# Two-layer attention kernel: four weight sums made on VectorE instead of GpSimd, splits of the second layer's weights moved by a slot, bias summed in the projection's bank

**Profiler page.** How to read it: one execution, slowest core, us unless ns; L and a number is a source line. 1 busy time by engine, 2 the same in 40 slices (tenths; PEclk the granted TensorE clock), 3 DMA queues, 4 the chain that set the end, 5 groups by cost and what they waited for, 6 DMA issues and landing times.

```text
span 1821.0 us, 58307 instructions
## 1 busy us (share of the span) xinstructions
PE 1766.7 (97%) x25572; PEld 1500.9 (82%) x25572; DVE 1506.6 (83%) x1965; ACT 889.0 (49%) x1689; POOL 838.5 (46%) x776
## 2 busy tenths in 40 slices
PE   7999999999999999999998799999999999999996
PEld 6788888888888888888776688888888888888885
DVE  4888888888888888888776688888888888888887
ACT  5455444445544445445454354554454554554542
POOL 2454554445554455552126345544545544545511
PEclk9999999999999999999998899999999999999998
DMA  9132312222212222212333122112222212222111
GB/s 220 37 83 72 77 43 65 66 60 67 65 41 61 65 60 71 60 44 73 102 77 94 36 60 60 53 48 66 66 66 60 57 45 65 66 65 59 44 47 42
DMA packets 124524, 118.63 MB, mean 65 GB/s; under 512 B 8816, under 2 KB 88688, under 8 KB 124272
## 3 DMA queue, kind: packets, MB, share of 16 engines
q1 hardware_dynamic: 123632, 113.85, 25.0%
q10 hardware_dynamic: 640, 1.05, 0.3%
HBM read 81.31 MB, written 33.55 MB: 63 GB/s over the span
## 4 chain that ended last, share of the span: by engine, by line
PE 93%; POOL 2%; DVE 2%; ACT 1%; issue 1%; DMA 0%; SPq 0%; POOLq 0%; DVEq 0%; ACTq 0%
PE acc L553 34%; PE acc L612 19%; PE acc L695 12%; PE acc L700 6%; PE att L657 6%; PE att L644 5%; PE att L674 5%; PE acc L582 4%; POOL x_lo L1284 1%; PE att L612 1%; ACT probsT L910 1%; POOL w_raw L1267 0%; ACT v_rows L905 0%; DMA x_in<-in_x 0%; POOL w_sum L1261 0%
## 5 line engine op out<-in xcount | busy, mean ns | idle before, releaser
L553 PE MATMUL acc<-x_hi,wqk_hi 128*128 128x256 f32 x1568 | 486.1, 310 | 18.1 <-ACT partial L891 17.9
L553 PE MATMUL acc<-x_lo,wqk_hi 128*128 128x256 f32 x1568 | 443.1, 283 | 0.0
L553 PE MATMUL acc<-x_hi,wqk_lo 128*128 128x256 f32 x1568 | 441.9, 282 | 0.0
L1249 POOL TENSOR_TENSOR var_eps<-mean_var,epsilon 128x1 f32<-128x1 f32 x128 | 24.5, 192 | 867.6 <-DVE mean_var L1115 867.6
L891 ACT ACTIVATE partial<-acc,bias_qkv 128x256 f32<-128x256 f32 x336 | 159.0, 473 | 416.4 <-PE acc L553 416.3
L553 PEld LDWEIGHTS acc<-x_hi,wqk_hi 128*128 128x128 f32 x1568 | 296.7, 189 | 44.7 <-issue 18.8
L553 PEld LDWEIGHTS acc<-x_lo,wqk_hi 128*128 128x128 f32 x1568 | 298.0, 190 | 0.0
L553 PEld LDWEIGHTS acc<-x_hi,wqk_lo 128*128 128x128 f32 x1568 | 296.3, 189 | 0.0
L910 ACT ACTIVATE probsT<-att 128x1024 f32<-128x1024 f32 x123 | 126.5, 1028 | 307.1 <-PE att L657 307.1
L1083 DVE TENSOR_TENSOR probs<-probs,row_max 128x1024 f32<-128x1024 f32 x128 | 204.7, 1599 | 4.4
L695 PE MATMUL acc<-wvp_hi,yT_hi 128*128 128x512 f32 x512 | 203.9, 398 | 1.4 <-ACT yT_hi L921 1.4
(11 more groups left out here) (97 smaller groups left out, 3299.0 us busy)
## 6 DMA issues: line engine op xcount, KB each, us to landing
x_res<-in_x SPq DMA_DIRECT2D x64, 256.0 KB, 2.7
hidden<-x_res SPq DMA_DIRECT2D x64, 256.0 KB, 2.1
x_in<-hidden SPq DMA_DIRECT2D x64, 256.0 KB, 5.1
x_res<-hidden SPq DMA_DIRECT2D x64, 256.0 KB, 2.7
out<-x_res SPq DMA_DIRECT2D x64, 256.0 KB, 2.1
x_in<-in_x SPq DMA_DIRECT2D x60, 256.0 KB, 5.3
w_raw<-in_L_gnn_Wqkv SPq DMA_DIRECT2D x96, 64.0 KB, 2.0
w_raw<-in_L_gnn_Wqkv SPq DMA_DIRECT2D x16, 128.0 KB, 6.0
```

Of the source, the lines that this page charges most:

```text
L553: last = nc.tensor.matmul(bank, w[:, e, kk, P * j:P * (j + 1)], xs[:, e, kk, :], start=(e in (A11, A12, S3) and kk == 0 and i == 0), stop= ...
```

**Timings so far.**

- median of 3 runs: 1821.03 us (1820.71 to 1822.75)
- profiled execution: 1822.81 us, its span in the trace 1821.0 us
- TensorE busy: 1766.7 us, 97%
- VectorE busy: 1506.6 us, 83%
- ScalarE busy: 889.0 us, 49%
- GpSimd busy: 838.5 us, 46%
- granted TensorE clock, mean: 0.991
- chain that ended last: PE 93%, POOL 2%, DVE 2%, ACT 1%, issue 1%

**Task.**

```python
def _gnn_ref(x, Wqkv, bqkv, Wproj, bproj, adj):      # the same for both layers
    b, n, e = x.shape                                # 128, 64, 512
    h, dh = (16, 32)
    qkv = (x @ Wqkv + bqkv).reshape(b, n, 3, h, dh)
    qkv = jnp.transpose(qkv, (2, 0, 3, 1, 4))
    q, k, v = (qkv[0], qkv[1], qkv[2])
    mask = adj + jnp.eye(n, dtype=adj.dtype) > 0
    scores = jnp.einsum('bhnd,bhmd->bhnm', q, k) * (1.0 / jnp.sqrt(dh))
    scores = jnp.where(mask[None, None], scores, jnp.finfo(scores.dtype).min)
    attn = jax.nn.softmax(scores, axis=-1)
    y = jnp.einsum('bhnm,bhmd->bhnd', attn, v)
    y = jnp.transpose(y, (0, 2, 1, 3)).reshape(b, n, e)
    return y @ Wproj + bproj

x = _layernorm(x + _gnn_ref(x, *layer0, adj), axis=-1)
x = _layernorm(x + _gnn_ref(x, *layer1, adj), axis=-1)
```

**Modification.** Of six weight sums that GpSimd makes in the slots of the SUMS table, four are made by VectorE with the same four operations: three at the end of its slots (0, 2), (0, 3) and (16, 2), ahead of the residual, and one in the middle of slot (16, 3). Those of slots (17, 0) and (17, 1) stay on GpSimd. At the end of layer 0 the plain splits of layer 1's weights are made in slots (14, 0), (14, 1) and two in (15, 1), where they were in (14, 1), (14, 2), (15, 1) and (15, 2); the loads and the split of its value weights move with them, and the transposes of stage 15 go into slot (15, 2). The mixed bias is formed a slot earlier, in `acc[:, 3, :]` instead of `acc[:, 2, :]`, ahead of the projection. The arithmetic stays the same.

```diff
--- before.py
+++ after.py
@@ -112,20 +112,25 @@
 LATE = {(0, 0): (0, 0, SUMMED), (0, 1): (0, 1, SUMMED), (0, 2): (0, 2, SUMMED), (1, 0): (0, 3, SUMMED),
-        (STAGES - 2, 1): (1, 0, PLAIN), (STAGES - 2, 2): (1, 1, PLAIN),
-        (STAGES - 1, 1): (1, 2, PLAIN), (STAGES - 1, 2): (1, 3, PLAIN),
+        (STAGES - 2, 0): (1, 0, PLAIN), (STAGES - 2, 1): (1, 1, PLAIN),
+        (STAGES - 1, 1): (1, 2, PLAIN),
         (STAGES, 2): (1, 0, SUMMED), (STAGES, 3): (1, 1, SUMMED),
         (STAGES + 1, 0): (1, 2, SUMMED), (STAGES + 1, 1): (1, 3, SUMMED)}
-LOW_AT_ONCE = (STAGES - 1, 1), (STAGES - 1, 2)
-
-SUMS = {(0, 2): (0, 2), (0, 3): (0, 3), (STAGES, 2): (1, 0), (STAGES, 3): (1, 1), (STAGES + 1, 0): (1, 2),
-        (STAGES + 1, 1): (1, 3)}
-
-MIX_SLOT = (2, 2)
+LOW_AT_ONCE = ((STAGES - 1, 1),)
+LAST_PLAIN = (STAGES - 1, 1), (1, 3, PLAIN)
+
+
+SUMS = {(STAGES + 1, 0): (1, 2), (STAGES + 1, 1): (1, 3)}
+DVE_SUMS_LAST = {(0, 2): (0, 2), (0, 3): (0, 3), (STAGES, 2): (1, 0)}
+DVE_SUMS_WITHIN = {(STAGES, 3): (1, 1)}
+
+MIX_SLOT = (2, 1)
 def transposed(k, p):
+    if k == STAGES - 1:
+        return (0, 1, 2, 3) if p == 2 else ()
     return ((0, 1), (2, 3))[p] if k < LAST - 1 and p < 2 else ()
@@ -451,19 +456,14 @@
                         for j in range(2):
                             load_pair(1, j)
-                    if (k, p) == (STAGES - 2, 3):
+                    if (k, p) == (STAGES - 2, 2):
                         sp.wait_ge(w_lo_done, w_count(1, 0, A22))
                         load_second_v(0)
-                    if (k, p) == (STAGES - 1, 0):
+                    if (k, p) == (STAGES - 2, 3):
                         sp.wait_ge(w_lo_done, w_count(1, 1, A22))
                         load_second_v(1)
-                    if (k, p) == (STAGES - 1, 1):
-                        for j in (2, 3):
-
-                            sp.wait_ge(vw_lo_done, j + 1)
-                            load_pair(1, j)
                     if k == STAGES - 1 and p >= 2:
                         sp.wait_ge(w_lo_done, w_count(1, p, A22))
@@ -500,6 +500,11 @@
                         sp.wait_ge(normed_done, n + p - 1)
                         store(int(n + p - 2 >= LAYER_PAIRS), n + p - 2, (p + 2) % 4)
+                    if (k, p) == (STAGES - 1, 0):
+                        for j in (2, 3):
+
+                            sp.wait_ge(vw_lo_done, j + 1)
+                            load_pair(1, j)
             for k in range(2 * STAGES):
                 stage(k)
@@ -603,9 +608,6 @@
                 if half == 0 and v >= PAIRS:
                     pe.wait_ge(v_saved, v)
-                if half == 0 and v == PAIRS * (MIX_SLOT[0] + 1) + MIX_SLOT[1] + 1:
-
-                    pe.wait_ge(bias_out_done, 2)
                 bank = first_v_bank(v) if v < PAIRS else acc[:, 2, :]
                 for kk in range(2):
                     for i, (xs, w) in enumerate(((x_hi, wvp_hi), (x_lo, wvp_hi), (x_hi, wvp_lo))):
@@ -690,6 +692,9 @@
                 pe.wait_ge(side_done, chained(min(pair + 6, ALL_PAIRS)))
+                if pair == PAIRS * MIX_SLOT[0] + MIX_SLOT[1] - 1:
+
+                    pe.wait_ge(bias_out_done, 2)
                 for blk in range(BLK):
                     for i, w in enumerate((wvp_hi, wvp_lo)):
                         nc.tensor.matmul(acc[:, 3, :], yT_hi[:, blk, :], w[:, blk, E:2 * E],
@@ -753,6 +758,10 @@
                         product(r, e)
                     values(group + within[0], 0)
                     transpose_probs(pair - 1, k)
+                    if (k, p) == MIX_SLOT:
+
+                        pe.wait_ge(side_done, chained(r) + 1)
+                        mix_bias(1, acc[:, 3, :])
                     product(r, S1)
                     values(group + within[0], 1)
                     attend(pair - 1, k)
@@ -766,10 +775,6 @@
                     attend(pair - 1, k)
                     product(r, S4)
                     product(r, A22)
-                if (k, p) == MIX_SLOT:
-
-                    pe.wait_ge(v_saved, group + p + 1)
-                    mix_bias(1, acc[:, 2, :])
                 if pair > 0:
                     project(pair - 1)
                 for t in behind:
@@ -966,6 +971,8 @@
                     split_next(p == 3, B11)
                     save_chain(r, 1)
                     split_next(p == 3, B21, T2)
+                for half in LATE_V.get((k, p), ()):
+                    split_v(1, half)
                 if pair > 0:
                     save_probsT(pair - 1, k)
                 if seven:
@@ -986,8 +993,8 @@
                     split_next(p == 3, B21)
                 if drained(k):
                     exponentials(pair)
-                for half in LATE_V.get((k, p), ()):
-                    split_v(1, half)
+                if (k, p) in LATE and (k, p) in LOW_AT_ONCE:
+                    split_pair(*LATE[k, p])
                 for t in within + behind:
                     save_values(group + t)
                 if seven:
@@ -995,8 +1002,10 @@
                 if eight:
                     split_next(p == 2, T2, T3)
                     split_next(p == 3, B12, B22)
-                if (k, p) in LATE:
+                if (k, p) in LATE and (k, p) not in LOW_AT_ONCE:
                     split_pair(*LATE[k, p])
+                if (k, p) == LAST_PLAIN[0]:
+                    split_pair(*LAST_PLAIN[1])
             for k in range(2 * STAGES):
                 for p in range(PAIRS):
@@ -1120,6 +1129,27 @@
                 dve.wait_ge(rstd_done, pair + 1)
                 nc.vector.tensor_scalar(x_res[:, q, :], x_res[:, q, :], mean_var[:, pair % 2, 0:1],
                                         rstd[:, pair % 2:pair % 2 + 1], ALU.subtract, ALU.mult).then_inc(normed_done, 1)
+
+            def sum_pair(layer, j):
+
+                index = BLK * layer + j
+                a11, a12, a21, a22 = (raw_block(False, j, m, kh) for m in range(2) for kh in range(2))
+                dve.wait_ge(pair_raw_loaded[j % 2], pair_raw_count(layer, j, SUMMED))
+
+                dve.wait_ge(w_sum_done, 4 * index)
+                if index >= 2:
+
+                    dve.wait_ge(w_lo_done, w_count((index - 2) // BLK, (index - 2) % BLK, S1))
+                nc.vector.tensor_tensor(w_sum[:, j % 2], a21, a22, ALU.add).then_inc(w_sum_done, 1)
+
+                dve.wait_ge(w_sum_done, 4 * index + 1)
+                nc.vector.tensor_tensor(a21, a11, a21, ALU.subtract).then_inc(w_sum_done, 1)
+
+                dve.wait_ge(w_sum_done, 4 * index + 2)
+                nc.vector.tensor_tensor(a11, w_sum[:, j % 2], a11, ALU.subtract).then_inc(w_sum_done, 1)
+
+                dve.wait_ge(w_sum_done, 4 * index + 3)
+                nc.vector.tensor_tensor(a12, a12, a11, ALU.subtract).then_inc(w_sum_done, 1)
             def mix_bias(layer, kts):
@@ -1184,6 +1214,14 @@
                 in_front = divmod(pair - 1, PAIRS)
                 if in_front in LATE and in_front not in LOW_AT_ONCE:
                     split_pair(*LATE[in_front])
+                if in_front == LAST_PLAIN[0]:
+                    split_pair(*LAST_PLAIN[1])
+                if (k, p) in DVE_SUMS_WITHIN:
+                    sum_pair(*DVE_SUMS_WITHIN[k, p])
+                for half in LATE_V.get((k, p), ()):
+                    split_v(1, half)
+                if (k, p) == MIX_SLOT:
+                    finish_bias(1, acc[:, 3, :])
                 if seven:
                     add_diff(r, 1)
                 filled = r is not None and within
@@ -1197,17 +1235,15 @@
                 if seven:
                     add_diff(r, 0)
-                for half in LATE_V.get((k, p), ()):
-                    split_v(1, half)
+                if (k, p) in DVE_SUMS_LAST:
+                    sum_pair(*DVE_SUMS_LAST[k, p])
                 if (k, p) in LOW_AT_ONCE:
                     split_pair(*LATE[k, p])
                 if transposed(k, p):
                     transpose_x(k + 2, transposed(k, p))
-                if k == MIX_SLOT[0] and p < 2:
+                if (k, p) in ((1, 3), (2, 0)):
                     dve.wait_ge(mixed_raw_loaded, 16)
-                    mix_bias(1, (2 * p, 2 * p + 1))
-                if (k, p) == MIX_SLOT:
-                    finish_bias(1, acc[:, 2, :])
+                    mix_bias(1, (0, 1) if k == 1 else (2, 3))
                 if pair > 0:
                     residual(pair - 1)
@@ -1255,6 +1291,9 @@
                 index = BLK * layer + j
                 a11, a12, a21, a22 = (raw_block(False, j, m, kh) for m in range(2) for kh in range(2))
                 pool.wait_ge(pair_raw_loaded[j % 2], pair_raw_count(layer, j, SUMMED))
+
+                if index:
+                    pool.wait_ge(w_sum_done, 4 * index)
                 if index >= 2:
                     pool.wait_ge(w_lo_done, w_count((index - 2) // BLK, (index - 2) % BLK, S1))
```

**After the run.** The kernel needs nearly the same time, 0.31% less.

The changed kernel takes 1815.61 us, median of 8 runs (1814.64 to 1816.96), against 1821.07 us (1820.23 to 1822.84) before: ratio 0.9969, 95% interval 0.9959 to 0.9978. It is faster by 5.5 us, clear of noise, and not by the 14 us that were forecast.

The account below looks back on a forecast made before the run. TensorE, busy 97% of the span, bounds the kernel, so only its waits can be won: 9.5 + 1.7 + 1.4 + 1.3 + 1.0 = 14.9 us, 1806 us; with 1 us kept back 1807 us, range 1803 to 1812.

Parts of the forecast that it names:

- VectorE's lateness in stage 0: Stage 0, where two sums move to VectorE: it may be late somewhere; 1 us kept back from the gain.
- no wait of TensorE lies in stage 0: Stage 0: two sums but no TensorE wait lie there, said beside the 1 us kept back.
- The sums of layer 1: Start of layer 1: TensorE's first chain-bank wait, 7.03 us, and the lower clock behind it both go, 9.5 us.
- The sum in slot (16, 2): Slot (16, 2): ScalarE no longer holds for this sum, which gives about 1 us more.
- The two waits that were to stay: Start of layer 1: sums of (17, 0) and (17, 1) stay on GpSimd, so 10.9 of 17.9 us waiting stays.
- The moved splits and transposes: They take away TensorE's waits for low parts of weights, 1.7 us, and for VectorE's scores, 1.4 us.
- The bias in the projection's bank: The projection's bank takes away TensorE's wait for the saved values, 1.3 us.
- the way to a slower kernel: Slots (0, 2), (0, 3), (16, 2), (16, 3): sums awaiting loads delay residual and scores 4 us or more each; 1826 us; slower 0.02.

**Why the prediction was wrong in size, and near in layer 1.**

The prediction was a gain of 14 us, 1807 us with a range of 1803 to 1812. The kernel takes 1815.6 us, a gain of 5.5 us. The direction was right; the term that failed is VectorE's lateness in stage 0, for which 1 us was kept back and which cost 6.6 us. The reading behind it, that no wait of TensorE lies in stage 0, was wrong too: the trace of before has one of 1.3 us in slot (0, 3), for ScalarE's copy of the transposed probabilities behind GpSimd's weight sum. (Slot (k, p) is one of the four parts of stage k; stages 0 to 15 are layer 0, 16 to 31 layer 1.)

**The main cause of the missing gain: the weight sums of slots (0, 2) and (0, 3), while GpSimd works.** The change gains in layer 1 and at the end of layer 0 and gives 6.6 us back in stage 0. With these two sums alone put back on GpSimd, the kernel takes 1808.98 us, 6.6 us less than the 1815.61 us with the change, and the traces say the same: between slots (0, 1) and (1, 0) the changed kernel falls 6.2 us behind, and with the two sums back 0.0 us.

**What the loss is made of.** A sum's operation takes 0.42 us on VectorE when GpSimd is idle, as in slots (16, 2) and (16, 3), and 1.37 to 1.51 us while GpSimd makes low parts of the inputs, as in slot (0, 3). There four operations took 5.7 us instead of 1.7, the residual behind them came late, and TensorE stood 3.73 us for it. After this wait the clock was at its lower level, 1.2 GHz (granted 0.50 from 109 to 113 us):

```profile
108.56 4.18 PE acc L558 x18
...
123.46 1.63 PE acc L558 x12
```

These are rows of the chain that ended last, after: 0.23 us for a matmul right behind the wait, 0.14 us a slot later, so 18 matmuls lost about 1.7 us (18 times 0.232 less 0.136). The six matmuls of the values behind them took 1.68 us instead of 1.40. The wait and the clock together are 5.7 of the 6.2 us; the delay that the first sum left, 0.4 us, is most of the rest. With GpSimd's four operations beside the second sum cut to 8 of 256 columns (the rest of those low parts is left out), VectorE's work and order unchanged, the four operations took 1.7 us, the wait was gone, and the kernel took 1810.61 us, 5.0 us less. So it is not the sums' own 1.7 us, nor their place, but the two engines at once. The first sum, in slot (0, 2), was stretched in both (1.50 and 1.40 us for its first two operations beside GpSimd, 0.43 us for the others), and with the second at full speed the kernel was only 0.4 us behind in slot (1, 0). Whether the second sum alone would have cost as much was not tried.

The Trainium skill, page "SBUF — State Buffer", section "Who interferes with whom", says that a VectorE instruction with two inputs in SBUF contends with a GpSimd instruction that reads SBUF, and that the ports which the two share are an exclusive lock. The trace agrees: both inputs of the sums lie in SBUF, and the four operations went at the pace of GpSimd's four beside them, 5.7 us against 6.52. The other side is in the trace too: VectorE's low part of `yT`, with one input in PSUM, took 0.69 us at 99.99 us, in the middle of GpSimd's work, and 0.63 us at 85.44 us beside an idle GpSimd.

**The sums of layer 1 were sized nearly right, somewhat too high.** With the sum on VectorE, TensorE no longer waits for the chain bank at the start of slot (17, 0). The 7.03 us of waiting and the lower clock behind it were put at 9.5 us. Against the trace of before they gave 9.8, but that execution was 1.7 us longer than the median; with only the splits moved, the same 7.03 us wait cost 8.6 us in the trace, as the clock came back sooner behind it (1.73 us for the values' six matmuls instead of 2.56). The sum in slot (16, 2) was put at 1 us and gave 1.1. With only these two sums moved, the kernel gains 9.0 us (1812.00 us), where 10.5 were forecast for them. The trace shows why nothing was stretched: in these slots GpSimd was waiting 3.50 and 5.20 us for ScalarE's high parts when VectorE made the sums.

**The two waits that were to stay, stayed.** The sums of slots (17, 0) and (17, 1) are still on GpSimd, behind the statistics of the slot before, and TensorE waits 5.4 us twice, 10.8 us in all, as before (5.41 and 5.42).

**The moved splits and transposes were sized rightly.** They were to take away 1.7 and 1.4 us of waits. The changed kernel's trace gains 3.3 us in stage 15, and with this part of the change alone the kernel gains 3.6 us (1817.37 us).

**The bias in the projection's bank gave nothing.** It was to take away the wait of 1.3 us for the saved values. That wait went, but two of the four mixing steps moved into slot (1, 3), where GpSimd makes low parts. They took 1.18 and 1.65 us, where before, in slot (2, 0), they took 0.45 and 0.75 us, and TensorE waited 1.31 us for the residual behind them. Between slots (0, 1) and (2, 2) the kernel with the stage 0 sums put back loses 0.2 us. It is the same error as in stage 0: the work was counted at its price beside an idle engine.

**What is left.** With the stage 0 sums put back the kernel is at 1809.0 us, 3 us above the 1806 that the forecast gains add up to. The bias is 1.5 us of it (0.2 lost instead of 1.3 won) and the layer 1 sums another 1.5 (9.0 instead of 10.5); the splits gave 0.5 more than forecast. The last 0.5 us is within the spread of the runs.

**Why the danger was seen and not priced.** The prediction named VectorE's lateness in these slots as the way to a slower kernel, with delays of 4 us or more, but took as its reason that the sums would wait for their loads. They did not: in slot (0, 3) the sum begins at 102.07 us right behind the operation before it. The reason was in the trace of before already. In slot (0, 3) there, GpSimd's low parts run from 99.37 to 105.38 us, just where VectorE's sum was to go, and VectorE's operations with two SBUF inputs had two prices in it, as the low parts of weights in two neighbouring slots of before show:

```profile
62.41 1.09 DVE L1038 TENSOR_TENSOR wqk_lo<-w_raw,wqk_hi 128x256 fp32r<-128x256 f32 x3
...
80.71 2.18 DVE L1038 TENSOR_TENSOR wqk_lo<-w_raw,wqk_hi 128x256 fp32r<-128x256 f32 x3
```

GpSimd was idle beside the first row and made input sums beside the second.

**What to carry to other kernels.**

Before work moves from GpSimd to VectorE, look up what GpSimd will be doing in the new place, and price the work by rows of VectorE beside a busy GpSimd: here 1.4 us instead of 0.42. The same move was worth 9.0 us in two slots of layer 1, where TensorE was waiting for the sum and GpSimd stood idle beside VectorE, and cost 6.6 us in two slots of stage 0, where VectorE had hardly a pause (0.53 us from 75 to 108 us) and GpSimd was at work, so such a change is better made and measured slot by slot than as one. A wait of TensorE costs more than its length while the clock is at the lower level behind it: the same 7.03 us of waiting cost 8.6 us in one trace and 9.8 in another.

**What the runs showed of the hardware that was not expected.**

Two engines that work on different tiles of SBUF held each other up: VectorE's 128x256 additions and subtractions went from 0.42 to between 1.37 and 1.51 us, while GpSimd's four low parts took 6.52 us instead of the 6.01 in the trace of before, and VectorE's were back at 0.42 to 0.44 us with GpSimd's operations cut short. The granted clock does not fall behind every wait alike: behind one wait of 1.69 us in slot (15, 3) it stayed at 1.00 in the trace of before, and behind the same wait of 1.69 us it was 0.83 over 10 us in the kernel with only the layer 1 sums moved. Nor does it come back alike: behind the same wait of 7.03 us the values' matmuls took 2.56 us in one trace and 1.73 in another.
